# Applying the second attention of the last image in the first slots of the quantised layer

## The chip, the cores and the metric

One core of one Trainium2 chip runs the program. The metric is the device time of one execution in microseconds (us). The kernel before took 2363.99 us in the median of three runs (2362.68 to 2368.26).

## The reference, cut to what matters

Sixteen images of 96 channels and 56x56 pixels go through group norm and a convolution block with attention over channels and a two-matrix MLP; then comes a second, linear attention over the 3136 tokens of an image, and at last a quantised two-matrix layer over the tokens of the first 15 images (five groups of three). The last image ends with the second attention:

```python
x = x + _L0_conv_ref(_gn(x), ...)
t = _to_tokens(x)
t = t + _L1_attn_ref(_ln_t(t), ...)
t = t + _L1_ffn_ref(_ln_t(t), ...)
# in _L1_attn_ref: out = q @ (A - lambda * A), A = sum over the image's tokens of fk(k) fv(v)
# in _bitlinear: gs = n // NUM_GROUPS with n = 16 images, 5 groups: rows 15.. stay 0
```

The state A of an image needs all its tokens, so the attention can be applied only after its last tile has been through the first half.

## The kernel before, in words

An image is cut into seven tiles of 448 pixels (`T`), 112 tiles in all; a tile is a matrix of 97 rows (96 channels and their mean) by 448. The program has three blocks that follow each other, with a barrier of all engines between them: `setup`, `phase2` (the convolution block and the second attention) and `phase3` (the quantised layer). Each block is one list of instructions per engine, written out slot by slot: in slot s every engine works on several tiles, each at another step of the chain, and waits on semaphores for the others. Tiles between `phase2` and `phase3` go through HBM (`x4_d`, named ffn_stream).

In `phase2` the slots run to TT + LF - 1 = 122 (L616). The chain that touches the change is that of the second attention. The normalised tile goes into a ring `y3` of 11 tiles (L1110), the tile itself into a ring `x3` of 15 (L1127). Once an image's state is complete, two small matmuls and their copies make its matrix `mix1` (the steps of `e_step` and `e_link`, L966 to L982 and L1190 to L1197). Eleven slots (`LF`) after a tile's first step, in slot s = t + 11, PE applies `mix1` to the tile (L1393, a float32 matmul that the trace shows as two instructions), DVE adds the result and a bias to `x3` in place (L1142, semaphore `f_x4`), and SP stores it: to ffn_stream for the first 15 images (L730 and L731), to the output for the last (L728). PE's next apply waits for DVE's previous addition (`wait(pe, f_x4, t)`, L1392), since both use the one bank `x_ps`. The last image is tiles 105 to 111, so its applies stand in slots 116 to 122; in these slots no other work is left. At the end SP waits for all stores (L782), and then comes the barrier.

`phase3` works on 105 tiles (`GN`). In slot s ACT squares tile s (L1549), PE sums the squares over channels for tile s-1 (L1651), DVE clamps them (L1600), POOL raises them to the power -1/2 (L1526), PE spreads the roots for tile s-2 (L1693), DVE multiplies (L1629), ACT and POOL split the result into two float16 parts y_hi and y_lo (L1538, L1521), and PE multiplies tile s-4 by the first weights (`product1`, L1639 and L1640). In the first ten slots POOL also sets the rows of ones of y_hi (L1510). For the first 21 tiles product1 is run twice with the same operands (L1657 to L1659). SP first issues the loads of eight tiles (two DMAs each, L1476 and L1477) and of six tiles for the end of the chain (L1481), and then, slot by slot, the next loads and the stores. The results stand in a ring `g_o` of OR = 26 tiles, which ACT fills from slot 27 on (L1544).

Of the kernel before, what the change touches and what calls it, by code (L numbers as in the profile page):

```python
# [21 lines left out]
ALU = mybir.AluOpType  # L22
# [4 lines left out]
N = H * W  # L27
ROWS = 8
T = ROWS * W
# [28 lines left out]
Y3T = 11  # L58
# [66 lines left out]
def build(nc, inp, out):  # L125
# [20 lines left out]
    with top:  # L146
# [37 lines left out]
        st_ok, g_dve, g_pe, g_pow = (sem(top, n) for n in ("st_ok", "g_dve", "g_pe", "g_pow"))  # L184
        middle = ExitStack()
        with middle:
            pad = [sb(middle, f"pad{n}", [128, PAD, PAD]) for n in range(2)]
            y1 = sb(middle, "y1", [128, T])
            y2 = sb(middle, "mid_y", [128, T])
            y3 = sb(middle, "y3", [128, Y3T * T])  # L190
            yT = [sb(middle, f"yT{i}", [CH, NCH, CX]) for i in range(2)]
            with early:
                consts_early = sb(early, "consts_early", [128, packed.shape[1] - kept])
                setup(nc, d, packed, locals())
            phase2(nc, locals())
# [3 lines left out]
def setup(nc, d, packed, v):  # L199
# [3 lines left out]
    with ctx:  # L203
# [32 lines left out]
        x0 = [sb(ctx, f"x0_{a}", [128, N]) for a in range(3)]  # L236
# [269 lines left out]
def phase2(nc, v):  # L506
# [4 lines left out]

    const, sb, ps, sem = v["const"], v["sb"], v["ps"], v["sem"]
# [7 lines left out]
    XCR, XIR, X3T, RT = 17, 5, 15, 16  # L520
# [6 lines left out]
    with ctx:  # L527
# [11 lines left out]
        x3 = sb(ctx, "x3", [CM, X3T * T])  # L539
# [28 lines left out]
        mix1 = [sb(ctx, f"mix1_{i}", [CX, CM]) for i in range(2)]  # L568
# [28 lines left out]
        stored = [sem(ctx, f"p2_stored{k}") for k in range(TILES)]  # L597
# [10 lines left out]
        f_app, f_x4 = sem(ctx, "f_app"), sem(ctx, "f_x4")  # L608
# [7 lines left out]
        SLOTS = range(-FIRST_CONV - 6, TT + LF)  # L616
# [65 lines left out]
        with nc.Block() as block:  # L682
            @block.sync
            def _(sp):
# [37 lines left out]
                def store(t):  # L722
                    i, k = divmod(t, TILES)
                    sp.wait_ge(f_x4, t + 1)
                    if i > 0:
                        sp.wait_ge(stored[k], 32 * i)
                    if i == B - 1:
                        sp.dma_start(od[i][:, tile(k)], x3_t(slice(0, C), t)).then_inc(stored[k], 32)  # L728
                    else:
                        sp.dma_start(x4_d[i, 0:C, tile(k)], x3_t(slice(0, C), t)).then_inc(stored[k], 16)  # L730
                        sp.dma_start(x4_d[i, MEAN:CM, tile(k)], x3_t(slice(MEAN, CM), t)).then_inc(stored[k], 16)  # L731
# [49 lines left out]
                for k in range(TILES):  # L781
                    sp.wait_ge(stored[k], 32 * B)  # L782
# [613 lines left out]
def phase3(nc, v):  # L1396
# [14 lines left out]
    SQ = 7  # L1411
    ctx = ExitStack()
    with ctx:
# [12 lines left out]
        o = sb(ctx, "g_o", [C, OR, T])  # L1426
# [23 lines left out]

        def has(n):
            return 0 <= n < GN

# [17 lines left out]
        with nc.Block() as block:  # L1471
            @block.sync
            def _(sp):
# [11 lines left out]
                for n in range(FR):  # L1485
                    load_xf(n)
                for s in SLOTS:
# [4 lines left out]
                    if has(n):  # L1492
                        sp.wait_ge(s_fin, n + 1)
                        if n >= SQ:
                            sp.wait_ge(stored[n % SQ], 16 * (n // SQ))
                        i, t = divmod(n, TILES)
                        sp.dma_start(od[i][:, tile(t)], o[:, n % OR, :]).then_inc(stored[n % SQ], 16)
                        if has(n + FR):
                            load_xf(n + FR)
                for k in range(SQ):  # L1500
# [28 lines left out]
            def _(act):  # L1529
                ac = nc.scalar.activation  # L1530
                for s in SLOTS:
# [8 lines left out]
                    if has(n):  # L1540
                        wait(act, s_out, n + 1)
                        if n >= OR:
# [21 lines left out]
            def _(dve):  # L1564
# [25 lines left out]
                for s in SLOTS:  # L1590
                    n = s - P2 - 3
# [41 lines left out]
            def _(pe):  # L1633
# [9 lines left out]
                for s in SLOTS:  # L1643
                    n = s - 1
# [9 lines left out]
                    if has(n):  # L1654
                        wait(pe, s_ylo, n + 1)
                        wait(pe, s_top1, n - 1 if n < HEAD else n)
                        if n < HEAD:  # L1657
# [60 lines left out]
```

## Time and profile before

| | |
|---|---|
| median of three runs | 2363.99 us (2362.68 to 2368.26) |
| the profiled execution, its own time | 2359.69 us |
| its span, first to last instruction | 2357.8 us |
| PE busy, share of the span | 2080.4 us, 88% |
| DVE / ACT / POOL busy | 72% / 56% / 63% |
| mean granted clock of PE | 0.953 of full |

The profiled execution's own time is 1.9 us longer than its span, and 4.3 us below the median of the runs. A busy PE is not PE at its peak: matmuls are pipelined, their ends are modelled, and a matmul takes twice as long where the granted clock is 0.5. Times in rows are us from the start of the span. `phase2` begins at 70.0 us and `phase3` at 1747.4 us.

### The profile page before, as it was taken

How to read it: one execution, taken by the hardware profiler on the slowest of the kernel's cores; microseconds unless marked ns; L12 is line 12 of the kernel's file. 1: busy time of each engine (PE TensorE's matmuls, PEld its weight loads, DVE VectorE, ACT ScalarE, POOL GpSimd, SP SyncE). 2: the span in 40 equal slices, each digit the busy share in tenths (PEclk: the TensorE clock that was granted, in tenths of full speed). 3: DMA queues.
4: the chain of work that ended last, by engine and by line, in shares of the span. 5: the costliest groups of instructions: out<-in, count | busy, mean ns of one | idle time of the engine just before them, and what ended most of it. 6: DMA issues, size and time to landing. Idle time of an engine off the chain costs nothing. (4 is left out here: it accounts for less than half of the span.)

```text
span 2357.8 us, 38981 instructions
## 1 busy us (share of the span) xinstructions
PE 2080.4 (88%) x12012; PEld 1343.0 (57%) x12012; DVE 1693.4 (72%) x3131; ACT 1314.9 (56%) x1713; POOL 1474.7 (63%) x1195
## 2 busy tenths in 40 slices
PE   3275488999998999999999999999879999999984
PEld 2033355666665666666666666666546566666642
DVE  4684877677988767888765655654426679999988
ACT  0112245666655666665566666665503677777784
POOL 1354466767775767887765555544426788898952
PEclk9987599999999999999999999999959999999997
DMA  5555431133332223222111111111021112333335
GB/s 124 124 147 131 117 75 46 39 99 82 100 84 56 59 59 81 72 65 61 45 53 45 45 46 46 40 31 32 20 80 51 37 36 77 105 106 105 93 99 176
DMA packets 119523, 176.01 MB, mean 75 GB/s; under 512 B 25621, under 2 KB 118682, under 8 KB 118938
## 3 DMA queue, kind: packets, MB, share of 16 engines
q1 hardware_dynamic: 119322, 173.53, 27.2%
q8 instruction: 102, 1.67, 0.3%
q14 instruction: 99, 0.81, 0.1%
HBM read 116.24 MB, written 57.19 MB: 74 GB/s over the span
## 5 line engine op out<-in xcount | busy, mean ns | idle before, releaser
L1019 DVE SCALAR_TENSOR_TENSOR cv<-pad,taps,cv 128x448 f32<-128x448 f32 x392 | 306.0, 807 | 2.2
L1270 PE MATMUL hid_ps<-mid_y,up 98*128 98x448 f32 x672 | 287.1, 564 | 21.3 <-DVE mid_y L1062 19.1
L797 POOL TENSOR_TENSOR root<-var,consts 112x4 f32<-112x4 f32 x112 | 137.4, 1227 | 230.0 <-DVE var L1081 229.9
L1369 PE MATMUL yz_ps<-h,down 128*97 128x448 f32 x672 | 271.8, 540 | 0.0
L801 POOL TENSOR_TENSOR lo<-sq,hi 97x448 bf16<-97x448 f32 x112 | 115.8, 1034 | 170.5 <-ACT hi L879 170.5
L1160 PEld LDWEIGHTS x_ps<-consts,root 112*97 112x97 f32 x1344 | 167.4, 166 | 88.2 <-issue 62.2
L918 ACT ACTIVATE sq<-x 97x448 f32<-97x448 f32 x112 | 64.6, 577 | 262.7 <-DVE x L1127 262.7
L868 ACT ACTIVATE h<-hid_ps 128x1344 f32<-128x1344 f32 x112 | 144.6, 1291 | 118.5 <-PE hid_ps L1270 117.8
L1160 PE MATMUL x_ps<-consts,root 112*97 112x112 f32 x1344 | 192.8, 266 | 13.7 <-POOL root L815 9.4
L1516 POOL TENSOR_SCALAR g_h_cut<-g_h 128x448 f32<-128x448 f32 x105 | 145.0, 1381 | 86.1 <-ACT g_h L1558 83.5
L1526 POOL TENSOR_TENSOR g_root<-g_var,consts 112x4 f32<-112x4 f32 x105 | 191.3, 1822 | 2.7 <-DVE g_var L1600 2.6
L1270 PEld LDWEIGHTS hid_ps<-mid_y,up 98*128 98x128 f32 x672 | 121.9, 193 | 121.7 <-issue 88.2
L815 POOL TENSOR_TENSOR root<-var,consts 112x4 f32<-112x4 f32 x112 | 121.6, 1085 | 97.9 <-DVE var L1131 97.9
L1237 PEld LDWEIGHTS yz_ps<-qkv,y 98*112 98x112 f32 x896 | 147.4, 178 | 51.5 <-issue 47.7
L1610 DVE TENSOR_REDUCE g_top<-g_pre_ps 128x1 f32<-128x1344 f32 x95 | 147.8, 1556 | 34.7 <-PE g_pre_ps L1640 34.7
L1237 PE MATMUL yz_ps<-qkv,y 98*112 98x192 f32 x896 | 166.7, 329 | 4.9 <-DVE x L1127 4.6
L1127 DVE SCALAR_TENSOR_TENSOR x<-yz_ps,down_b,xin 97x448 f32<-97x448 f32 x112 | 76.5, 683 | 122.5 <-PE yz_ps L1369 120.8
L820 POOL TENSOR_TENSOR lo<-sq,hi 97x448 bf16<-97x448 f32 x112 | 155.2, 1385 | 6.8 <-ACT hi L920 4.8
L1369 PEld LDWEIGHTS yz_ps<-h,down 128*97 128x97 f32 x672 | 102.1, 164 | 96.2 <-issue 96.2
L1558 ACT ACTIVATE g_h<-g_hid_ps,g_scale 128x1344 f32<-128x1344 f32 x105 | 145.0, 1381 | 18.7 <-PE g_hid_ps L1640 14.3
L877 ACT ACTIVATE sq<-x 97x448 f32<-97x448 f32 x112 | 64.6, 577 | 160.9 <-DVE x L1088 160.9
L859 ACT ACT_TABLE_LOAD x111 | 142.4, 1283 | 2.0
(261 smaller groups left out, 5518.5 us busy)
## 6 DMA issues: line engine op xcount, KB each, us to landing
xb<-in_x SPq DMA_DIRECT2D x112, 168.0 KB, 3.5
xc<-conv_stream SPq DMA_DIRECT2D x112, 168.0 KB
xin<-in_x SPq DMA_DIRECT2D x112, 168.0 KB
ffn_stream<-x SPq DMA_DIRECT2D x105, 168.0 KB
g_x<-ffn_stream SPq DMA_DIRECT2D x105, 168.0 KB
g_xf<-ffn_stream SPq DMA_DIRECT2D x105, 168.0 KB, 2.7
out<-g_o SPq DMA_DIRECT2D x105, 168.0 KB, 2.5
sx<-in_x SPq DMA_DIRECT2D x252, 56.0 KB, 2.0
```

Source lines behind the costliest of these rows:

```text
L820: tt(lo3[:, :], sq3[:, :], hi3[:, :], ALU.subtract).then_inc(n3_lo, 1)
L859: ac(split(kv_e[:, :, :]), yz_ps[0:CH, :, 0:4 * C], ACT.Exp, bias=const("minus_one")).then_inc(kv_exp, 1)
L868: ac(h[:, :, :], hid_ps[:, :, 0:T], ACT.Gelu).then_inc(h_ok, 1)
L1019: ins = stt(o, src, taps[:, k, at_:at_ + 1], o, ALU.mult, ALU.add)
L1160: last = turn(x_ps[0:CM, chunk(j)], root[:, j:j + 1].to_broadcast([CH, CM]), ident[0:CH, 0:CH])
L1237: last = mm(yz_ps[0:CH, j // 2, 2 * C * (j % 2):2 * C * (j % 2 + 1)], y3_t(CX, t, CH * j, CH), qkv1[:, C:3 * C], start=True, stop=True)
L1270: last = mm(hid_ps[:, m, 0:T], up[:, 128 * m:128 * m + 128], y2[0:CX, :], start=True, stop=True)
L1369: last = mm(y_ps[0:CM, 0:T], down[:, m, :], h[:, m, :], start=(m == 0), stop=(m == HB - 1))
L1516: nc.gpsimd.tensor_scalar(h_cut[n % 2][:, :], h[n % 2][:, HB - 1, :], QCLIP, None, ALU.min).then_inc(s_hcut, 1)
L1526: tt(root[n % 2][:, :], var[n % 2][:, :], half, ALU.pow).then_inc(n_pw, 1)
L1558: ac(h[n % 2][:, :, :], hid_ps[:, :, 0:T], ACT.Gelu, scale=scale1[g % 2][:, 0:1]).then_inc(s_h, 1)
L1610: reduce(top1[:, (n // GT) % 2, n % GT:n % GT + 1], first_ps(n)[:, :, 0:T], axis=AX.XY, op=ALU.max, apply_absolute_value=True).then_inc(s_ ...
```

## The change

The slots of `phase2` end at LAST + LF - 1 = 115, with LAST = 105 the first tile of the last image. The seven applies of tiles 105 to 111 are issued in `phase3`: three in slot 0, one in each of slots 1 to 4, ahead of the other work of PE and DVE in the slot, into three banks of `phase3`'s `g_hid_ps` in turn. SP issues the seven output stores behind its first loads and ahead of its first slot. The rings `y3` and `x3` and the tile `y1` become parts of one tensor `lanes`, which is there to the end; in `setup` two of the three first input slabs (`x0`) lie in it, and in `phase3` the ring of results does. ACT waits for the seven stores before it writes its first result. `mix1` and three kinds of semaphores are moved to the outer level.

```diff
@@ -55,7 +55,9 @@
 PAD = H + 2
 PE_BANDS = 2
 FAR = -1e30
-Y3T = 11
+Y3T, X3T = 11, 15
+LANES = Y3T + X3T + 1
+LAST = (B - 1) * TILES
 G_DVE = ["aggr", "sq", "moment", "copy", "gsq", "gvar", "var", "shift"]
 
 
@@ -182,12 +184,16 @@
         rstd = sb(top, "rstd", [128, 3])
         shift = sb(top, "shift", [128, 3])
         st_ok, g_dve, g_pe, g_pow = (sem(top, n) for n in ("st_ok", "g_dve", "g_pe", "g_pow"))
+        lanes = sb(top, "lanes", [128, LANES * T])
+        y3, x3 = lanes[:, 0:Y3T * T], lanes[0:CM, Y3T * T:(Y3T + X3T) * T]
+        y1 = lanes[:, (Y3T + X3T) * T:]
+        mix1 = [sb(top, f"mix1_{i}", [CX, CM]) for i in range(2)]
+        f_app, f_x4 = sem(top, "f_app"), sem(top, "f_x4")
+        x4_stored = [sem(top, f"x4_stored{k}") for k in range(TILES)]
         middle = ExitStack()
         with middle:
             pad = [sb(middle, f"pad{n}", [128, PAD, PAD]) for n in range(2)]
-            y1 = sb(middle, "y1", [128, T])
             y2 = sb(middle, "mid_y", [128, T])
-            y3 = sb(middle, "y3", [128, Y3T * T])
             yT = [sb(middle, f"yT{i}", [CH, NCH, CX]) for i in range(2)]
             with early:
                 consts_early = sb(early, "consts_early", [128, packed.shape[1] - kept])
@@ -233,7 +239,7 @@
         n2 = sb(ctx, "n2", [C, HID])
         u2 = sb(ctx, "u2", [C, HID])
         w1T = sb(ctx, "w1T", [C, HID])
-        x0 = [sb(ctx, f"x0_{a}", [128, N]) for a in range(3)]
+        x0 = [v["lanes"][:, (Y3T + TILES * a) * T:(Y3T + TILES * a + TILES) * T] for a in range(2)] + [sb(ctx, "x0_2", [128, N])]
         acc = [ps(ctx, f"setup_ps{i}", [128, 512]) for i in range(8)]
         x0_in = sem(ctx, "x0_in")
         ones_set = sem(ctx, "ones_set")
@@ -517,7 +524,7 @@
     qkv1, q1T, proj1, proj1_b, one_less = v["qkv1"], v["q1T"], v["proj1"], v["proj1_b"], v["one_less"]
     TT = B * TILES
     LT, LG, LF = 12, 11, 11
-    XCR, XIR, X3T, RT = 17, 5, 15, 16
+    XCR, XIR, RT = 17, 5, 16
     SXR, XBR, S0R, UR, CR, MR = 3, 2, 4, 3, 2, 2
     BT = IB * TILES
     FIRST_CONV = 40
@@ -536,7 +543,7 @@
         mrow = [sb(ctx, f"mrow{n}", [IB, MR, T]) for n in range(2)]
         xc = sb(ctx, "xc", [CM, XCR * T])
         xin = sb(ctx, "xin", [CM, XIR * T])
-        x3 = sb(ctx, "x3", [CM, X3T * T])
+        x3, mix1 = v["x3"], v["mix1"]
         x1 = [sb(ctx, f"x1_{i}", [CM, T]) for i in range(2)]
         h = sb(ctx, "h", [128, HB, T])
         h_diag = h[:, :, :].rearrange("p m t -> p (m t)")[:, 0:9 * 128].rearrange("p (k c) -> p k c", c=128)
@@ -565,7 +572,6 @@
         mix0 = [sb(ctx, f"mix0_{i}", [CX, CM]) for i in range(2)]
         state = sb(ctx, "state", [C, C])
         state_proj = sb(ctx, "state_proj", [C, CM])
-        mix1 = [sb(ctx, f"mix1_{i}", [CX, CM]) for i in range(2)]
 
         hid_ps = ps(ctx, "hid_ps", [128, 3, 512])
         yz_ps = ps(ctx, "yz_ps", [128, 2, 512])
@@ -594,7 +600,6 @@
         tap = [sem(ctx, f"tap{n}") for n in range(2)]
         m_pe = [sem(ctx, f"m_pe{n}") for n in range(2)]
         m_act = [sem(ctx, f"m_act{n}") for n in range(2)]
-        stored = [sem(ctx, f"p2_stored{k}") for k in range(TILES)]
         diag_ok, c_pe = sem(ctx, "diag_ok"), sem(ctx, "c_pe")
         t_T, t_sq, t_sum, t_diff, t_var, t_pw, t_y, t_gram = (
             sem(ctx, f"t_{n}") for n in ("T", "sq", "sum", "diff", "var", "pw", "y", "gram"))
@@ -605,7 +610,7 @@
             sem(ctx, f"n3_{n}") for n in ("hi", "lo", "var", "cp", "pw", "bc", "y"))
         up_ok, h_ok, down_ok, x3_ok = (sem(ctx, n) for n in ("up_ok", "h_ok", "down_ok", "x3_ok"))
         kv_mm, kv_exp, kv_f, kv_state = (sem(ctx, n) for n in ("kv_mm", "kv_exp", "kv_f", "kv_state"))
-        f_app, f_x4 = sem(ctx, "f_app"), sem(ctx, "f_x4")
+        f_app, f_x4, stored = v["f_app"], v["f_x4"], v["x4_stored"]
         b_pe, b_dve, b_act, b_pool = (sem(ctx, f"b_{n}") for n in ("pe", "dve", "act", "pool"))
         e_pe, e_dve = sem(ctx, "e_pe"), sem(ctx, "e_dve")
 
@@ -613,7 +618,7 @@
         B_DVE = ["gram", "gw", "prod", "norms", "raw", "keyed", "logit", "nmax", "rsum", "attn", "proj", "mix"]
         E_PE = ["proj", "mix"]
         E_DVE = ["gauss", "state", "proj", "mix"]
-        SLOTS = range(-FIRST_CONV - 6, TT + LF)
+        SLOTS = range(-FIRST_CONV - 6, LAST + LF)
 
         def has(t):
             return 0 <= t < TT
@@ -724,11 +729,8 @@
                     sp.wait_ge(f_x4, t + 1)
                     if i > 0:
                         sp.wait_ge(stored[k], 32 * i)
-                    if i == B - 1:
-                        sp.dma_start(od[i][:, tile(k)], x3_t(slice(0, C), t)).then_inc(stored[k], 32)
-                    else:
-                        sp.dma_start(x4_d[i, 0:C, tile(k)], x3_t(slice(0, C), t)).then_inc(stored[k], 16)
-                        sp.dma_start(x4_d[i, MEAN:CM, tile(k)], x3_t(slice(MEAN, CM), t)).then_inc(stored[k], 16)
+                    sp.dma_start(x4_d[i, 0:C, tile(k)], x3_t(slice(0, C), t)).then_inc(stored[k], 16)
+                    sp.dma_start(x4_d[i, MEAN:CM, tile(k)], x3_t(slice(MEAN, CM), t)).then_inc(stored[k], 16)
 
                 for k in range(SXR):
                     load_stats(3 * TILES + k)
@@ -779,7 +781,7 @@
                     if has(s - LF):
                         store(s - LF)
                 for k in range(TILES):
-                    sp.wait_ge(stored[k], 32 * B)
+                    sp.wait_ge(stored[k], 32 * (B - 1))
 
             @block.gpsimd
             def _(pool):
@@ -1409,6 +1411,8 @@
     ONES = 3
     SLOTS = range(GN + P3 + 1)
     SQ = 7
+    lanes, mix1, proj1_b = v["lanes"], v["mix1"][(B - 1) % 2], v["proj1_b"]
+    assert OR <= LANES and TILES < P2
     ctx = ExitStack()
     with ctx:
         x4 = sb(ctx, "g_x4", [CM, XR, T])
@@ -1423,7 +1427,7 @@
         h_hi = [sb(ctx, f"g_h_hi{i}", [128, HB - 1, T], F16) for i in range(3)]
         h_lo = [sb(ctx, f"g_h_lo{i}", [128, HB - 1, T], F16) for i in range(2)]
         h_cut = [sb(ctx, f"g_h_cut{i}", [128, T]) for i in range(2)]
-        o = sb(ctx, "g_o", [C, OR, T])
+        o = lanes[0:C, 0:OR * T].rearrange("c (r t) -> c r t", t=T)
         top1 = sb(ctx, "g_top1", [128, 2, GT])
         top2 = sb(ctx, "g_top2", [C, 2, GT])
         gamma = sb(ctx, "gamma", [128, 2])
@@ -1448,8 +1452,22 @@
         s_cut, s_fin = (sem(ctx, f"g_{n}") for n in ("s_cut", "s_fin"))
         gam, gam_row, gam_top, gam_col, gam_s = (sem(ctx, f"gam_{n}") for n in ("part", "row", "top", "col", "scale"))
 
+        f_app, f_x4, x4_stored = v["f_app"], v["f_x4"], v["x4_stored"]
+
         def has(n):
             return 0 <= n < GN
+
+        def last_tiles(s):
+
+            return [k for k in (range(3) if s == 0 else [s + 2]) if k < TILES]
+
+        def last_x(k):
+            a = (Y3T + (LAST + k) % X3T) * T
+            return lanes[0:CM, a:a + T]
+
+        def last_y(k):
+            a = (LAST + k) % Y3T * T
+            return lanes[0:CX, a:a + T]
 
         def first_ps(n):
 
@@ -1484,6 +1502,9 @@
                     load_x4(n)
                 for n in range(FR):
                     load_xf(n)
+                for k in range(TILES):
+                    sp.wait_ge(f_x4, LAST + k + 1)
+                    sp.dma_start(od[B - 1][:, tile(k)], last_x(k)[0:C]).then_inc(x4_stored[k], 16)
                 for s in SLOTS:
                     if has(s - 2) and has(s - 2 + XR):
                         sp.wait_ge(n_y, s - 1)
@@ -1497,6 +1518,8 @@
                         sp.dma_start(od[i][:, tile(t)], o[:, n % OR, :]).then_inc(stored[n % SQ], 16)
                         if has(n + FR):
                             load_xf(n + FR)
+                for k in range(TILES):
+                    sp.wait_ge(x4_stored[k], 32 * (B - 1) + 16)
                 for k in range(SQ):
                     sp.wait_ge(stored[k], 16 * (GN // SQ))
 
@@ -1539,6 +1562,9 @@
                     n = s - P2 - 2
                     if has(n):
                         wait(act, s_out, n + 1)
+                        if n == 0:
+                            for k in range(TILES):
+                                act.wait_ge(x4_stored[k], 32 * (B - 1) + 16)
                         if n >= OR:
                             act.wait_ge(stored[(n - OR) % SQ], 16 * ((n - OR) // SQ + 1))
                         ac(o[:, n % OR, :], out_ps[0:C, 0:T], ACT.Identity, bias=b2[:, 0:1]).then_inc(s_o, 1)
@@ -1588,6 +1614,9 @@
                             ts(col, col, QB, None, ALU.mult).then_inc(gam_s, 1)
 
                 for s in SLOTS:
+                    for k in last_tiles(s):
+                        dve.wait_ge(f_app, LAST + k + 1)
+                        stt(last_x(k), hid_ps[0:CM, k % 3, 0:T], proj1_b[:, 0:1], last_x(k), ALU.add, ALU.add).then_inc(f_x4, 1)
                     n = s - P2 - 3
                     if has(n):
                         wait(dve, s_o, n + 1)
@@ -1641,6 +1670,10 @@
                     return last
 
                 for s in SLOTS:
+                    for k in last_tiles(s):
+                        if k >= 3:
+                            pe.wait_ge(f_x4, LAST + k - 2)
+                        mm(hid_ps[0:CM, k % 3, 0:T], mix1[:, :], last_y(k), start=True, stop=True).then_inc(f_app, 1)
                     n = s - 1
                     if has(n):
                         wait(pe, n_sq, n + 1)
@@ -1654,6 +1687,8 @@
                     if has(n):
                         wait(pe, s_ylo, n + 1)
                         wait(pe, s_top1, n - 1 if n < HEAD else n)
+                        if n == 1:
+                            pe.wait_ge(f_x4, LAST + TILES)
                         if n < HEAD:
                             product1(first_ps(n), n)
                         product1(first_ps(n), n).then_inc(s_pre, 1)
```

## Rows read from the trace of the kernel before

**Rows 1.** The page: PE's granted clock in 40 slices of the span, in tenths.
```profile
PEclk9987599999999999999999999999959999999997
```

**Rows 2.** Timeline, end of phase2: start, length, engine, line, work, [idle before, releaser].
```profile
1725.70 0.68 DVE L1142 SCALAR_TENSOR_TENSOR x<-x_ps,proj_b,x 97x448 f32<-97x448 f32 x1 [1.14 <-PE x_ps L1393]
...
1726.77 0.27 SPq L731 DMA_DIRECT2D ffn_stream<-x  x1
1744.25 0.68 DVE L1142 SCALAR_TENSOR_TENSOR x<-x_ps,proj_b,x 97x448 f32<-97x448 f32 x1 [1.97 <-PE x_ps L1393]
...
1747.43 0.33 SPq L1476 DMA_DIRECT2D g_x<-ffn_stream  x1
```

**Rows 3.** The line of the output stores: their lengths, first and last start.
```profile
L728 SPq DMA_DIRECT2D out<-x x7: 337/337/343, 1729.1 to 1745.0; - x7
```

**Rows 4.** SP's own waits, 1690 to 1760: total, times, longest (us).
```profile
SPq L782 <- DMA out<-x: 1.5, 1, 1.5
```

**Rows 5.** Stretches around the boundary: length, busy time (instructions) by engine, clock, DMA.
```profile
core 0: us, PE busy (x) PEld busy (x) DVE busy (x) ACT busy (x) POOL busy (x), PEclk, DMA share, GB/s
...
1726.40:1744.90 18.50, 12.47 (x14) 2.81 (x14) 4.75 (x7) 0.00 (x0) 0.00 (x0) 0.50 0.22 65
1744.90:1750.50 5.60, 0.00 (x0) 0.00 (x0) 0.04 (x1) 0.58 (x1) 2.42 (x2) 0.50 0.41 117
1750.50:1758.40 7.90, 7.55 (x40) 7.49 (x41) 1.73 (x5) 2.65 (x5) 5.61 (x6) 0.50 0.86 260
1758.40:1763.00 4.60, 4.60 (x14) 2.07 (x15) 0.16 (x1) 0.58 (x2) 4.40 (x5) 0.50 0.18 51
1763.10:1830.00 66.90, 66.90 (x475) 46.14 (x475) 43.12 (x60) 19.92 (x39) 41.96 (x42) 1.00 0.18 51
1834.90:1841.50 6.60, 6.60 (x21) 3.04 (x22) 2.27 (x5) 1.04 (x2) 2.00 (x2) 0.50 0.10 29
```

**Rows 6.** Timeline, first slots of phase3.
```profile
1750.51 1.66 PE L1651 MATMUL g_sm_ps<-consts,g_sq 97*112 97x1 f32 x8 [6.29 <-ACT g_sq L1549]
...
1752.20 0.16 DVE L1600 TENSOR_SCALAR g_var<-g_sm_ps 112x4 f32<-112x4 f32 x1 [7.26 <-PE g_sm_ps L1651]
...
1754.83 1.51 PE L1651 MATMUL g_sm_ps<-consts,g_sq 97*112 97x1 f32 x8
1754.87 1.01 POOL L1526 TENSOR_TENSOR g_root<-g_var,consts 112x4 f32<-112x4 f32 x1
...
1755.94 1.21 POOL L1510 MEMSET g_y_hi<- 32x1344 f16 x1
...
1757.04 1.51 PE L1651 MATMUL g_sm_ps<-consts,g_sq 97*112 97x1 f32 x8
1757.23 1.03 POOL L1521 TENSOR_TENSOR g_y_lo<-g_y,g_y_hi 97x448 f16<-97x448 f32 x1
...
1758.42 0.53 PE L1639 MATMUL g_pre_ps<-g_y_hi,w 100*128 100x448 f16 x1
```

**Rows 7.** Timeline of PE: the first product1 of the second and the third tile.
```profile
1764.08 0.35 PE L1639 MATMUL g_hid_ps<-g_y_hi,w 100*128 100x448 f16 x1
...
1767.48 0.35 PE L1639 MATMUL g_pre_ps<-g_y_hi,w 100*128 100x448 f16 x1
```

**Rows 8.** Timeline of PE: six float32 matmuls of 448 columns, at full and at half clock.
```profile
1702.31 2.42 PE L1369 MATMUL yz_ps<-h,down 128*97 128x448 f32 x6
...
383.63 4.22 PE L1270 MATMUL hid_ps<-mid_y,up 98*128 98x448 f32 x6 [4.54 <-DVE mid_y L1062]
```

**Rows 9.** Stretches early in phase2, columns as in rows 5.
```profile
298.90:308.90 10.00, 6.58 (x30) 2.94 (x30) 6.13 (x13) 4.84 (x8) 4.59 (x4) 1.00 0.19 46
309.10:312.30 3.20, 3.20 (x14) 2.46 (x13) 2.54 (x3) 0.00 (x0) 3.20 (x4) 0.50 0.11 37
384.20:387.40 3.20, 3.20 (x6) 1.55 (x5) 1.44 (x3) 0.00 (x0) 0.00 (x0) 0.50 0.00 0
387.60:398.00 10.40, 9.64 (x68) 6.77 (x67) 6.85 (x18) 4.39 (x8) 4.47 (x4) 1.00 0.09 20
```

## The prediction

> **What bounds the kernel now.** I read the slices of the granted clock first. Thirty-eight of 40 show 8 to 10 tenths; slice 30, where the two blocks meet, shows 5 [rows 1]. So I looked at that boundary in time. After tile 104 the end of `phase2` is a chain of two engines: DVE adds a tile, PE may then apply the next, DVE waits for it. From the addition of tile 104 (1725.70) to that of tile 111 (1744.25) there are seven such rounds in 18.55 us, 2.65 us each [rows 2]. In the whole stretch PE runs 14 instructions, DVE seven, ACT and POOL none, and the clock is at its lower level, 1.2 GHz [rows 5]. Nothing else is left to hide these rounds: they are the path. Then SP waits 1.5 us for the last output store [rows 4], and 2.4 us after that store's issue (1745.0) `phase3` issues its first load (1747.43) [rows 2, 3].
>
> `phase3` fills its pipeline for 11 us. PE has nothing until 1750.51, because tile 0 must be loaded and squared; then it works on small matmuls for four slots at the lower clock, nearly without a gap (7.55 of 7.90 us), and the first product1 starts at 1758.42 [rows 5, 6]. During it the clock goes up: half until 1763.0, full from 1763.1 on [rows 5]. From then on PE is busy all the time, and a slot takes 3.40 us (1764.08 to 1767.48) [rows 5, 7]. That is the state to which the two versions have to be compared: whoever starts the third product1 earlier at full clock has won that difference.
>
> **What the change removes.** The seven rounds go. The last two stores of `phase2` are then those of tile 104; the second is issued at 1726.77 instead of 1745.0 [rows 2, 3], 18.2 us earlier. I let the same 2.4 us pass from there to `phase3`. The nearest row is the store wait of 1.5 us [rows 4]; if the landing cost nothing the gain would be 1.5 us larger, and since the bytes are the same I give the other side 1 us. So `phase3` starts at about 1729.2, call it +0.
>
> **What it adds, and what hides it.** PE gets 14 instructions of 98x448 float32. Six such in a row take 2.42 us at full clock [rows 8], so a pair costs about 0.75 us back to back, and 1.5 us at half clock. Three pairs stand in slot 0, the fourth in slot 1 has nothing to wait for but DVE's first addition, long done: four pairs follow one another at once, 6.0 us at half clock. PE's idle time ahead of L1651 hides 3.1 us of it (1747.43 to 1750.51) [rows 2, 6]. What is not hidden depends on the clock.
>
> Rows first: six matmuls of this kind in a row, starting at 383.63, ran at half clock from 384.2 to 387.4, and from 387.6 on the clock was full [rows 8, 9]; product1, starting at 1758.42, had it full 4.7 us later [rows 5, 6]. The four pairs are a longer uninterrupted train than the first of these, so I let the clock rise at +4.7, the later of the two delays. Then three pairs are done at +4.6, the fourth at +5.4, and L1651 of tile 0 runs from +5.4 to +6.1; its clamp ends near +6.4. From here the fill hangs on POOL, not on PE: before, between the clamp (1752.36) and product1 stand two powers, two settings of ones and y_lo, 1.01 + 1.21 + 1.01 + 1.21 + 1.03 = 5.5 us, one behind the other [rows 6]. With 0.4 us of semaphores product1 of tile 0 starts at +12.3, where it was +11.0 (1758.42 less 1747.43). PE's three remaining pairs, 0.75 us each at full clock, stand beside POOL's 2.2 us per slot and cost nothing. But this product1 runs at full clock: tiles 0 to 2 follow at 3.40 us, the third starts at +19.1; before it was +20.05 (1767.48) [rows 7]. The fill gives back 0.95 us.
>
> The bounds of this term: if the clock rose at +3, the third product1 would start at +18.4 (1.65 us gained); if not before product1's own train, the price is that of the first rival below (up to 7.5 us lost). I take +0.95 because both rows on trains of the same length or shorter show the rise.
>
> On the other side stands a rule of the Trainium skill ("TensorE: Matmul & The Clock Gate", section "A second HAM failure mode: psum-queue depth-cycling"): a PE that idles briefly between groups of matmuls often enough makes the clock go back and forth between its levels. This case agrees in one place: full from 298.9 to 308.9 with PE busy 6.58 of 10 us, half again from 309.1 [rows 9]. By the rule the clock would be lost again in slots 2 to 4, and the sum would come out between mine and the first rival's; by the rows behind my term it is 19.1 us.
>
> The other edits, with what covers them:
> - DVE's seven additions, 0.68 us each [rows 2], 4.8 us in a stretch where DVE is busy 1.73 of 7.90 us [rows 5]: nothing. Uncovered it would be the 4.8 us.
> - SP's seven waits and stores stand ahead of its first slot, so the load of tile 8 is queued behind the seventh addition, about +12 plus seven issues of 0.34 us [rows 3], by +13 (it could not go before tile 0's multiply in slot 2 anyhow). ACT reads tile 8 in slot 8, after product1 of tile 3, that is past +22. Some 9 us of slack, so nothing; if it were late, ACT would wait by as much.
> - The seven stores, 168 KB each, now run beside the loads of the fill, when DMA is 0.86 busy [rows 5]; they are behind them in the queue. Nothing on the path; if they slowed the loads after tile 7, the same 9 us cover it.
> - PE waits for the seventh addition before product1 of tile 1 (+12.5 against +15.7), ACT for the stores in slot 27: nothing.
> - The shared tensor changes addresses only. The loads and statistics of `setup` are the same in number; nothing.
>
> **The sum.** 18.2 + 0.95 = 19.1 us against the profiled execution's own 2359.69 us gives 2340.6. The median of the runs shown is 4.3 us above that execution, so I forecast 2363.99 - 19.1 = 2344.9, 2345 rounded. A change of this kernel under 0.3% (7.1 us) can't be told from none; these are 0.8%.
>
> One thing I can't place: near 1835 to 1841.5, at the end of the first group, the clock is half for 6.6 us [rows 5]. Everything there comes 19 us earlier, and the dip may fail to come or come elsewhere; at twice the speed its work would take 3.3 us less. That belongs in the range, on both sides.
>
> **Rivals.**
> 1. *The clock stays low through the fill* (or falls back, the skill's rule above). Then the four pairs end at +6.1, three more add 4.5 us to four slots that PE already fills at half clock, product1 starts between +17.6 and +18.5, 6.6 to 7.5 us later than before, and raises the clock as before. Gain 18.2 - 6.7 = 11.5 us: 2352.5. For it: through the 18.5 us of the rounds the same matmuls, PE busy 12.47 us of it, left the clock down [rows 5]. Against: there a wait stands between any two, here four pairs stand together. Chance 0.22, falling back included.
> 2. *The boundary doesn't move.* Something other than the last store holds the barrier at the old place, and the applies are then extra work: between no gain and a few us. Against it: SP's only wait at the end is for the output store [rows 4], and nothing else is at work after 1726.4 but these rounds [rows 5]. 2361 or so; chance 0.05.
> 3. *Slower: the head of `phase3` stays at half clock.* Its slots are PE's: 3.40 us at full clock, where product1's twelve matmuls and the small ones would take twice that. If the new mixture in front keeps the clock from rising when product1 begins, each slot costs 3.3 us more; beyond (18.2 + 7.1) / 3.3, eight slots, the kernel is slower by a measurable amount. With 12 slots: 2363.99 - 18.2 + 39.6 = 2385. Against it: product1's own train raised the clock in 4.7 us from a start at half [rows 5], and the trains stay as they are. Chance 0.04.
>
> **How the numbers follow.** Forecast 0.69, rivals 0.22, 0.05 and 0.04. The forecast's own range is 2344.9 less 1.5 (landing) and 0.7 (a rise at +3), or more by 1 (landing), with the dip of 3.3 us on either side: 2339.4 to 2349.2. To hold 8 in 10 I take in the first rival's 2352.5 and leave out the other two: 2339 to 2354. Faster by over 0.3% is the forecast and the first rival, 0.91; within 0.3% is the second, 0.05; slower the third, 0.04.
>
> **What would show it.** In the profile after: `phase3`'s first load near 1729; four pairs of float32 matmuls on `g_hid_ps` behind each other on PE, the last about +5.4; the clock full by about +5 and no half level until the end of the first group; the first product1 near +12.3, the third near +19.1, 3.40 us apart; no wait of ACT for tile 8. The forecast is wrong in its first term if the first load is not between 1727.5 and 1730.5, in its second if the clock is half at the first product1, and altogether if the stretch from the third product1 to the end (590 us) has changed by more than the dip.

## The result, and the profile after

The changed kernel took 2351.24 us in the median of 20 runs (2342.26 to 2372.42), the kernel before 2365.85 (2357.34 to 2384.11) beside them; the ratio is 0.9952, with an interval of 0.9932 to 0.9972. A second set of 12 runs on another occasion gave 2358.94 against 2365.59, ratio 0.9983 (0.9951 to 1.0015). So by the medians it is faster by some 7 to 15 us, where 19.1 were forecast; the interval of the first set leaves out 1, that of the second doesn't. Both kernels scatter, the changed one a little more: the standard deviation of its 20 runs is 9.3 us, that of the 20 beside them 7.7.

The profiled execution took 2352.97 us, its span is 2351.1 us. On its page slice 30 of the granted clock shows 7 where it showed 5 [rows 1]:

```profile
PEclk9987579999999999999999999999979999999997
```

Its timeline across the boundary (to be read against [rows 2, 6, 7]; the line numbers have moved, L1142 is now L1144, L1476 is L1494, L1651 is L1684, L1639 is L1668, and L1676 is the apply in `phase3`):

```profile
1732.70 0.68 DVE L1144 SCALAR_TENSOR_TENSOR lanes<-x_ps,proj_b,lanes 97x448 f32<-97x448 f32 x1 [1.14 <-PE x_ps L1395]
...
1733.77 0.27 SPq L733 DMA_DIRECT2D ffn_stream<-lanes  x1
...
1735.86 0.32 SPq L1494 DMA_DIRECT2D g_x<-ffn_stream  x1
...
1735.90 6.17 PE L1676 MATMUL g_hid_ps<-lanes,mix 98*97 98x448 f32 x8 [3.30 <-PEq L687]
...
1741.91 0.86 PE L1684 MATMUL g_sm_ps<-consts,g_sq 97*112 97x1 f32 x8
...
1743.91 5.07 SPq L1507 DMA_DIRECT2D out<-lanes  x7
...
1748.92 0.56 PE L1668 MATMUL g_pre_ps<-g_y_hi,w 100*128 100x448 f16 x1 [0.32 <-POOL g_y_lo L1544]
...
1749.03 0.43 SPq L1494 DMA_DIRECT2D g_x<-ffn_stream  x1
...
1755.51 0.54 PE L1668 MATMUL g_hid_ps<-g_y_hi,w 100*128 100x448 f16 x1
...
1760.55 0.35 PE L1668 MATMUL g_pre_ps<-g_y_hi,w 100*128 100x448 f16 x1
```

The seven rounds are gone. SP's own waits (total, times, longest) have the last store of tile 104 where the last output store stood [rows 4]:

```profile
SPq L784 <- DMA ffn_stream<-lanes: 1.2, 1, 1.2
```

From the second store of tile 104 to `phase3`'s first load it is 2.1 us (1733.77 to 1735.86), where it was 20.7 (1726.77 to 1747.43) [rows 2]: 18.6 us removed, 18.2 forecast. Times with a plus count from `phase3`'s first load. The four pairs (the two PE instructions of an apply are a pair, and matmuls without a gap between them a train) follow one another from +0.04 to +6.2. The first product1 starts at +13.1, the second at +19.65, the third at +24.7; before it was +11.0, +16.65 and +20.05. The fill, which should have given back 0.95 us, costs 4.6. Its stretches show where (columns as in rows 5):

```profile
1735.90:1741.80 5.90, 5.90 (x8) 2.41 (x9) 2.05 (x3) 1.15 (x2) 2.38 (x2) 0.50 0.69 205
1742.00:1748.60 6.60, 6.31 (x47) 4.91 (x45) 4.43 (x9) 2.37 (x5) 5.21 (x5) 1.00 0.94 309
1748.80:1758.80 10.00, 9.88 (x33) 5.37 (x34) 2.23 (x4) 1.14 (x3) 7.73 (x9) 0.50 0.26 79
1759.00:1826.00 67.00, 65.20 (x460) 44.56 (x457) 42.72 (x59) 19.80 (x38) 40.76 (x41) 1.00 0.18 50
```

The clock rose on the pairs, at +6.0, and was lost at +12.8, just ahead of the first product1, for ten microseconds.

That explains the boundary, and not yet the span, which is 6.7 us shorter: the removed 18.6 less 4.6 would make 14. The other 7 us lie ahead of the boundary; the last store of tile 104 comes at 1733.8 instead of 1726.8. That part of the program is the same in both, but for the place of some buffers. Whether these 7 us belong to the change is the second question.

### The profile page after: what moved, and what is told of

It is laid out like the page before. It is cut to its first block and busy times, and to the rows that moved or that the text cites. A ratio compares the mean times of both kernels' runs of the same rounds, so it can differ in the third digit from the quotient of the medians.

```text
span 2351.1 us, 38970 instructions
## 1 busy us (share of the span) xinstructions
PE 2080.6 (88%) x12012; PEld 1344.1 (57%) x12012; DVE 1694.6 (72%) x3131; ACT 1315.1 (56%) x1713; POOL 1475.8 (63%) x1195
## 5 line engine op out<-in xcount | busy, mean ns | idle before, releaser
L1272 PE MATMUL hid_ps<-mid_y,up 98*128 98x448 f32 x672 | 289.5, 568 | 21.3 <-DVE mid_y L1064 19.1
L920 ACT ACTIVATE sq<-lanes 97x448 f32<-97x448 f32 x112 | 64.7, 578 | 264.2 <-DVE lanes L1129 264.2
L1162 PE MATMUL x_ps<-consts,root 112*97 112x112 f32 x1344 | 192.9, 266 | 13.2 <-POOL root L817 9.4
L1549 POOL TENSOR_TENSOR g_root<-g_var,consts 112x4 f32<-112x4 f32 x105 | 191.4, 1823 | 4.9 <-DVE g_var L1629 4.8
L1239 PEld LDWEIGHTS yz_ps<-qkv,lanes 98*112 98x112 f32 x896 | 147.4, 178 | 51.5 <-issue 47.6
L1639 DVE TENSOR_REDUCE g_top<-g_pre_ps 128x1 f32<-128x1344 f32 x95 | 147.9, 1557 | 35.3 <-PE g_pre_ps L1669 35.1
L1239 PE MATMUL yz_ps<-qkv,lanes 98*112 98x192 f32 x896 | 166.4, 329 | 4.9 <-DVE lanes L1129 4.6
L1129 DVE SCALAR_TENSOR_TENSOR lanes<-yz_ps,down_b,xin 97x448 f32<-97x448 f32 x112 | 76.6, 684 | 124.4 <-PE yz_ps L1371 120.7
L879 ACT ACTIVATE sq<-x 97x448 f32<-97x448 f32 x112 | 64.6, 577 | 161.5 <-DVE x L1090 161.5
```

What stands on the lines that cost most here:

```text
L1162: last = turn(x_ps[0:CM, chunk(j)], root[:, j:j + 1].to_broadcast([CH, CM]), ident[0:CH, 0:CH])
L1239: last = mm(yz_ps[0:CH, j // 2, 2 * C * (j % 2):2 * C * (j % 2 + 1)], y3_t(CX, t, CH * j, CH), qkv1[:, C:3 * C], start=True, stop=True)
L1272: last = mm(hid_ps[:, m, 0:T], up[:, 128 * m:128 * m + 128], y2[0:CX, :], start=True, stop=True)
L1549: tt(root[n % 2][:, :], var[n % 2][:, :], half, ALU.pow).then_inc(n_pw, 1)
L1639: reduce(top1[:, (n // GT) % 2, n % GT:n % GT + 1], first_ps(n)[:, :, 0:T], axis=AX.XY, op=ALU.max, apply_absolute_value=True).then_inc(s_ ...
```

## The experiments

"First load" is `phase3`'s first load, "phase3" the time from there to the end of the span (610.4 us before: 2357.8 less 1747.4). "Half" and "full" are the two levels of PE's granted clock, 1.2 and 2.4 GHz. Each run has one profiled execution, whose times and stretches are given; the medians are over all its executions.

**The two kernels again.** After, unchanged:

> The changed kernel once more. Two places are in question: the fill (first load of phase3 to the third product1), which took 24.7 us in the profile of after against 20.05 us before and 19.1 us forecast, and the part up to the last store of tile 104, which was 7.0 us longer than before. Theory 1 (fill): the clock rises on the four pairs and is lost again ahead of the first product1; where it rises early in the train (+3.4 to +5) it is kept and the fill takes 18.5 to 19.5 us, where it rises late (+6) it is lost again and the fill takes 21 to 26 us. Theory 2 (early part is slower by the change, in every execution, since the first slabs lie in the shared tensor): the last store of tile 104 is issued near 1733.8 again. Theory 3 (chance): that store comes anywhere from 1724 to 1734. Ratio to before: theory 1 and 3 together 0.992 to 0.996; theory 2 0.995 to 0.997.

```profile
1737.40:1743.40 6.00, 5.97 (x8) 2.44 (x9) 2.05 (x3) 1.15 (x2) 2.42 (x2) 0.50 0.70 206
1743.40:1755.20 11.80, 11.80 (x47) 9.00 (x46) 4.46 (x9) 2.66 (x5) 8.58 (x8) 0.50 0.58 188
1755.30:1778.40 23.10, 23.10 (x83) 13.48 (x83) 6.82 (x10) 3.13 (x6) 11.15 (x12) 0.50 0.16 46
1778.60:1839.00 60.40, 58.54 (x412) 39.92 (x410) 38.41 (x53) 17.71 (x34) 34.17 (x35) 1.00 0.18 50
```

These are the stretches of that execution (2365.6 us). The same train of four pairs did not raise the clock; the first product1 came at +17.8, and three and a half slots of product1 ran at half clock until +41.1. phase3 took 626.3 us. Nothing in my theory 1 held this case: it expected a lost clock to come back with the first product1, as it had before. The last store came at 1735.3. The ratio, 0.9983 (0.9951 to 1.0015), lies above what any of the theories gave.

Before, unchanged:

> The kernel before once more, for its spread. Theory 2: the second store of tile 104 is issued near 1726.8 again, as in the first profile. Theory 3: it differs by several us. Fill: 19 to 20.5 us in most executions, 24 where the clock misses the first product1 train; the clock stays half from about 1708 until that train in any case.

Store of tile 104 at 1728.0, first load at 1748.6, clock half until 15.6 us after it (15.7 in the first profile), third product1 at +20.06, phase3 610.4 us: the first execution over again. Its times in this set still run from 2356.5 to 2384.4.

**The removal alone.** The applies and their additions are left out, so the last image lacks its second attention; its seven stores stay, and go out without waiting for additions:

```diff
-            return [k for k in (range(3) if s == 0 else [s + 2]) if k < TILES]
+            return []
...
```

> The seven applies and additions are left out (the last image lacks its second attention); its stores and all else stay. This is the removal by itself. The boundary is as in after: first load of phase3 2.4 to 2.5 us after the last addition of phase2. The fill has no train, so the clock stays half until product1: first product1 at +11, third at +20 as before. Theory 1: time 18 to 19 us under before (ratio 0.992), the fill of after is what is missing there. Theory 2: 11 to 12 us under before (ratio 0.995), like after.

2352.67 us, ratio 0.9947 (0.9921 to 0.9974). The stretches:

```profile
1734.20:1745.00 10.80, 7.50 (x40) 7.45 (x41) 1.73 (x5) 3.18 (x6) 7.99 (x8) 0.50 0.80 245
1745.00:1761.50 16.50, 16.50 (x59) 9.44 (x59) 4.60 (x7) 2.71 (x6) 10.79 (x11) 0.50 0.32 103
1761.80:1826.00 64.20, 61.97 (x436) 42.27 (x435) 40.85 (x57) 18.76 (x36) 37.43 (x38) 1.00 0.17 50
```

The fill has no apply in it and the first product1 comes at +10.8, as before; and yet the clock stays half until +27.4, through two and a half product1 slots, and phase3 takes 616.2 us, 5.8 more than before. So a clock that stays down doesn't need the applies. Nearly the same work of PE, at the same distances from the first load, raised it at +15.7 before; the stores that now run beside the fill are the one thing added. Theory 1 missed this by those 5.8 us, and the time alone, which is theory 2's figure, would have misled.

**POOL's part of the fill.** One block of ones per slot:

```diff
-    ONES = 3
+    ONES = 1
```

> As after, but POOL sets one row block of ones per slot instead of three (1.2 us becomes about 0.4 us per slot, over 26 slots instead of ten). Tests whether the fill at full clock hangs on POOL. If so (theory 1): first product1 near +11 instead of +13.1, so soon behind the pairs that the clock is kept; third at +17.5 to +19, fill 2 to 6 us shorter than in after. If the fill hangs on PE alone: first product1 stays near +13, third at +19 to +25.

2348.06 us, ratio 0.9923 (0.9894 to 0.9952; the two longest, 2377.19 and 2378.79, are not in it), times from 2337.26 to 2378.79.

```profile
1733.10:1750.90 17.80, 17.78 (x54) 11.44 (x55) 6.51 (x12) 3.82 (x7) 7.40 (x10) 0.50 0.62 194
1750.90:1787.00 36.10, 36.10 (x130) 21.48 (x131) 11.26 (x16) 5.21 (x10) 13.58 (x17) 0.50 0.14 39
```

The profiled execution (2367.06) had the clock half through the fill and into the head of `phase3`, until +54.1, with the first product1 at +17.8 as in r1, where +11 was expected. PE was busy 17.78 of 17.80 us, so at half clock the fill hangs on PE, and this profile can't answer the question about POOL. The lowest time of all kernels is in this set.

**What costs, in one sum.** At half clock a slot of the head takes 6.56 us (+17.85 to +24.41 in r1), nearly twice the 3.40 us of [rows 7], so each microsecond at half after the first product1 costs about half a microsecond. Before, 4.7 us of it were paid. Then phase3 should be 610.4, plus the lateness of the first product1 against +11.0, plus (half-clock time after it - 4.7) / 2:

| execution | first product1 | half clock after it | by the sum | phase3 |
|---|---|---|---|---|
| after, first profile | +13.1 | 10.0 | 615.1 | 615.2 |
| r1, after | +17.8 | 23.2 | 626.5 | 626.3 |
| r3, no applies | +10.8 | 16.6 | 616.2 | 616.2 |
| r4, ones | +17.8 | 36.3 | 633.0 | 632.1 |
| r8, after | +12.3 | 0 | 609.4 | 609.7 |
| r9, long train alone | +16.7 | 16.6 | 622.1 | 622.1 |
| r11, after | +17.8 | 36.2 | 633.0 | 632.3 |

Two quantities, the lateness of the first product1 and the half clock after it, account for phase3 within 1 us. (r8 to r11 came later and were not used to find the sum.)

**A longer first train.** If interrupted trains are why the clock stays down, one long one must raise it:

```diff
-                        if n < HEAD:
+                        for _ in range(3 if n == 0 else n < HEAD):
                             product1(first_ps(n), n)
```

> As after, but product1 of the first tile is run four times instead of twice (24 matmuls in one train, 9.0 us at half clock). Theory 1b (what the four looks so far show: phase3 from its first load to the end took 610.4 us before, 615.2 and 626.4 in after, and the difference is the later first product1 plus half of the time that the clock stayed half after it, beyond the 4.7 us of before): a longer train raises the clock for certain, so the clock is full at latest 9 us after the first product1 begins, where it took 10 to 36 us; phase3 takes 611 to 620 us; the spread of the times shrinks by the 5 to 20 us that the late rises cost. Rival (the clock is kept down by something other than interrupted trains, e.g. by the time since its fall): it rises at +23 to +54 after the first load as before, phase3 takes 618 to 635 us.

```profile
1737.30:1743.80 6.50, 6.21 (x45) 4.81 (x44) 4.42 (x9) 2.36 (x5) 5.20 (x5) 1.00 0.95 302
1744.10:1750.60 6.50, 6.47 (x18) 2.71 (x19) 0.00 (x0) 0.00 (x0) 5.36 (x5) 0.50 0.32 97
1750.80:1822.00 71.20, 69.34 (x488) 47.35 (x486) 44.86 (x62) 20.85 (x40) 43.23 (x43) 1.00 0.18 50
```

The pairs raised the clock, it was lost at +12.9 as in the first profile of after, and came back at +19.7, 6.6 us into the train of 24 matmuls. phase3 took 615.8 us, the twelve added matmuls in it. The longest times are gone: 2340.72 to 2355.47, median 2348.75, ratio 0.9925 (0.9897 to 0.9954).

**A longer train in front, and no wait for POOL.** The applies of slot 0 twice, ones one block per slot:

```diff
+                        if s == 0:
+                            mm(hid_ps[0:CM, k % 3, 0:T], mix1[:, :], last_y(k), start=True, stop=True)
                         mm(hid_ps[0:CM, k % 3, 0:T], mix1[:, :], last_y(k), start=True, stop=True).then_inc(f_app, 1)
...
-    ONES = 3
+    ONES = 1
```

> As after, with POOL's ones one row block per slot, and each of the three applies of slot 0 issued twice (the second writes the same again), so that seven pairs, 10.5 us at half clock, stand in one train in slots 0 and 1. Theory 1b: the clock rises within 7 us of the train's start in every execution and, as POOL no longer stretches slots 1 to 4, stays full; first product1 at +13 to +15, third at +20 to +21.5, phase3 610 to 612 us; the whole 18 to 20 us under before, ratio 0.992, and a narrower spread. Rival (the train in front cannot raise the clock): half until +23 or later, phase3 over 618 us.

```profile
1730.70:1737.50 6.80, 6.80 (x10) 2.67 (x11) 1.19 (x2) 1.15 (x2) 0.89 (x2) 0.50 0.73 215
1737.70:1745.50 7.80, 7.80 (x52) 5.51 (x51) 4.92 (x10) 2.18 (x5) 4.57 (x6) 1.00 0.77 248
1745.50:1819.00 73.50, 71.27 (x499) 48.49 (x500) 45.62 (x66) 21.30 (x42) 52.66 (x65) 1.00 0.19 56
```

Full from +6.9 and kept, first product1 at +14.9, third at +21.7, phase3 612.0 us. Median 2346.31 (2344.14 to 2350.74), ratio 0.992 (0.9889 to 0.9951). Once more:

> The kernel of r6 once more, for its spread. Theory 1b: clock full by +7, kept, third product1 at +20 to +22, phase3 610.5 to 612.5 us, no time above 2356, ratio 0.990 to 0.994. If r6 was luck: the clock half until +20 or later, some times above 2360.

```profile
1735.50:1741.40 5.90, 5.85 (x8) 2.38 (x9) 0.68 (x1) 1.15 (x2) 0.93 (x2) 0.50 0.69 202
1741.60:1749.90 8.30, 8.30 (x53) 5.80 (x52) 5.65 (x11) 2.22 (x5) 4.62 (x6) 1.00 0.80 266
```

Full from +6.0 and kept, third product1 at +21.2, phase3 611.5; median 2349.22 (2343.95 to 2355.34), ratio 0.9925 (0.99 to 0.995). None of the 12 times of the two sets reaches 2356; of the 32 of after 17 do, up to 2372 and 2378. So this version is 0.8% faster than the kernel before, twice, and the long times of after are gone. Its medians are 2 to 13 us below those of after, but the two were not run beside each other in sets, and the intervals of their ratios overlap. The long train alone, with the ones as in after:

> As after, with each of the three applies of slot 0 issued twice, but POOL's ones three row blocks per slot as in after. Separates the two edits of r6. Theory 1b: the seven pairs raise the clock within 7 us in every execution; but slots 1 to 4 hang on POOL (first product1 near +15 to +17), PE idles between its groups there, and the clock is lost again in part of the executions. Then the spread is as wide as in after (standard deviation 8 to 10 us) and the median 2350 to 2360. If the train alone is enough: third product1 at +22 to +24, median 2347 to 2350, standard deviation under 5 us.

```profile
1733.20:1739.10 5.90, 5.85 (x8) 2.38 (x9) 0.68 (x1) 1.15 (x2) 2.42 (x2) 0.50 0.70 204
1739.30:1745.90 6.60, 6.55 (x39) 4.37 (x37) 4.38 (x9) 1.38 (x3) 3.04 (x3) 1.00 0.94 302
1746.10:1766.40 20.30, 20.26 (x72) 12.30 (x73) 5.91 (x9) 3.16 (x7) 13.24 (x13) 0.50 0.18 53
```

The clock rose at +6.0, but it was lost at +12.8 with the fill unfinished, and half until +33.3. Median 2357.73, ratio 0.9961 (0.9943 to 0.9979). The median is where expected; the spread is not as wide (2348.08 to 2362.33, a standard deviation of 4.1 us where 8 to 10 were expected). The two edits do different things by the times: with the ones alone (r4) the median is as low as with both, but the times reach 2379; with the train alone none is over 2363, but the median is 8 to 11 us higher. That the train raises the clock and the shorter POOL work lets product1 begin before it is lost fits this, and is argued from one profile of each edit alone. In r9 and r10 the clock rose at +6.0, when no more had run than the four pairs of after; only in r6, at +6.9, can the added pairs have had a part in it.

**The shared tensor alone**, on the kernel before, with the applies left in `phase2`:

```diff
-            y3 = sb(middle, "y3", [128, Y3T * T])
+        lanes = sb(top, "lanes", [128, LANES * T])
+        y3, x3 = lanes[:, 0:Y3T * T], lanes[0:CM, Y3T * T:(Y3T + X3T) * T]
...
```

> The kernel before with the shared tensor alone: rings, first slabs and results lie in it as after, but the seven applies stay in phase2. Theory 2 (the shared tensor slows the early part): the second store of tile 104 at 1731 to 1735 instead of 1726.8 and 1728.0, ratio 1.002 to 1.004. Theory 3 (that was chance): store anywhere from 1724 to 1736, ratio 0.999 to 1.001. Fill and head as before where the clock falls at the same distance from the first load (38.9 us ahead of it), that is full 15.6 us after it.

2364.83 against 2367.03, ratio 0.9979 (0.9953 to 1.0006); the store at 1729.6, phase3 610.1. The tensor costs nothing that can be measured. The store of tile 104 came at 1728.1 to 1735.3 in the other profiles of changed kernels, whose instructions up to there are the same, and at both ends of this in after itself: it moves by 7 us within one program. That the two profiles of the kernel before gave the two earliest values of all leaves a small systematic part open.

**After, two profiles more.**

> The changed kernel, a third look. Theory 1b: phase3 takes 590.4 us and the third product1's place (+18.5 to +20 where the train raised the clock for good), or more by half of the time at half clock after the first product1; the sum of the two terms accounts for it within 1 us. The second store of tile 104 between 1724 and 1736.

```profile
1732.10:1736.50 4.40, 4.33 (x6) 1.84 (x7) 1.37 (x2) 1.15 (x2) 2.43 (x2) 0.50 0.64 190
1736.60:1744.40 7.80, 7.19 (x49) 5.34 (x48) 5.31 (x11) 2.66 (x5) 5.53 (x6) 1.00 0.92 289
1744.40:1818.00 73.60, 71.37 (x498) 48.60 (x499) 45.30 (x64) 20.84 (x40) 48.62 (x48) 1.00 0.21 60
```

Here is the forecast itself: full from +4.4 (4.7 forecast) and kept, first product1 at +12.3 (12.3), third at +19.1 (19.1), phase3 609.7 us; 2343.69 us in all. Its timeline of POOL has the forecast's chain between the clamp and product1, one piece behind the other (L1549 the power, L1533 the ones, L1544 y_lo):

```profile
1738.59 1.01 POOL L1549 TENSOR_TENSOR g_root<-g_var,consts 112x4 f32<-112x4 f32 x1 [3.98 <-DVE g_var L1629]
1739.66 1.21 POOL L1533 MEMSET g_y_hi<- 32x1344 f16 x1
1740.95 1.01 POOL L1549 TENSOR_TENSOR g_root<-g_var,consts 112x4 f32<-112x4 f32 x1
1742.02 1.21 POOL L1533 MEMSET g_y_hi<- 32x1344 f16 x1
1743.31 1.04 POOL L1544 TENSOR_TENSOR g_y_lo<-g_y,g_y_hi 97x448 f16<-97x448 f32 x1
```

> The changed kernel, a fourth look. One of three cases: kept (as in r8: full by +5, third product1 near +19, phase3 609.5 to 610.5 us), lost again (as in the first profile of after: 613 to 617 us), never raised by the train (as in r1: over 618 us). In each the duration of phase3 is 610.4 us plus the lateness of the first product1 against +11.0, plus half of the time at half clock after it less half of 4.7 us, within 1 us.

```profile
1730.20:1736.40 6.20, 6.19 (x10) 2.56 (x10) 2.05 (x3) 1.16 (x2) 2.40 (x2) 0.50 0.69 211
1736.40:1748.00 11.60, 11.60 (x47) 8.89 (x46) 4.46 (x9) 2.66 (x5) 8.60 (x8) 0.50 0.57 185
1748.00:1784.00 36.00, 36.00 (x130) 21.49 (x131) 11.26 (x16) 5.21 (x10) 15.59 (x16) 0.50 0.13 39
1784.30:1838.00 53.70, 51.84 (x365) 35.28 (x362) 34.09 (x47) 15.63 (x30) 29.97 (x30) 1.00 0.17 50
```

And here the third case: never raised by the pairs, half until +54.1, phase3 632.3 us; 2364.40 us. Four profiles of one program gave 609.7, 615.2, 626.3 and 632.3 us for phase3. One with the removal alone gave 616.2.

## Why the prediction was right or wrong

**The removal** was right: seven rounds, 18.6 us against 18.2. The 0.3 us more (18.57 against 18.23) are the last store, from whose issue it takes 2.1 us to the next block instead of 2.4; they lie inside the bounds given. The sign set for this term was a bad one: the first load was to come between 1727.5 and 1730.5, and came at 1730.2 to 1737.4 in the four profiles, because the store ahead of it moves by 7 us from execution to execution; the time from the store to the load was 2.1 us in all four. With that the second rival, a boundary that doesn't move, is out.

**The fill** is the step that failed: "I let the clock rise at +4.7", with the clock kept from there, on which the term "The fill gives back 0.95 us" rests. It came out so in one profile of four (r8, 0.7 us given back in phase3). In one the clock rose and was lost again (4.8 us lost), in two it didn't rise on the four pairs at all (15.9 and 21.9 us lost). I had two rows in which a train raised the clock, and read them as what such a train does; they show what it can do. The mean of phase3 in the four profiles is 620.9 us, 10.5 more than in the first profile before, where I had 0.95 less. 18.6 less 10.5 leaves 8 us; the two sets of medians say 14.6 and 6.7. The 10.5 is rough: both profiled executions of the kernel before were 4 to 6 us below the medians of their sets, so its longer executions, up to 2384, are in no profile. That the first median, 2351.24, lies within the range given is partly luck: it is the middle of executions from 2342 to 2372, and the profiled one of that set, 1.7 us above it, is one in which the clock was lost again.

**The rest of phase3** held: from the third product1 to the end it took 590.4 us before, 590.5 in the first profile of after and 590.6 in r8, and the dip that I couldn't place came again, for some 7 us at the end of the first group, in both.

**The third rival's ground** failed with it. I held against it that product1's own train raises the clock in 4.7 us "and the trains stay as they are". They do stay, and in r3, with the fill of before, they needed 16.6 us. At half clock each train of twelve matmuls is followed by some 2 us of small ones, and in r3, r1 and r11 the clock stayed down for two and a half to five and a half slots. So the rival that was to be slower took part: 23.2 and 36.2 us at half clock after the first product1 in r1 and r11, three and a half to five and a half slots, short of the eight from which the kernel would be slower by a measurable amount. The first rival's 17.6 to 18.5 us for the first product1 at half clock was met (+17.8, in r1 and r11), its "raises the clock as before" was not; at 0.22 its half clock, with the falling back, had too little, as three profiles of four show one or the other.

**The rule of the Trainium skill** against the change ("TensorE: Matmul & The Clock Gate", section "A second HAM failure mode: psum-queue depth-cycling"), that idling between groups of matmuls makes the clock go back and forth, fits the first profile of after and r9: full from +6.0 to +12.8, then half. I gave the falling back less than its worth. That the idling was the cause is not shown: PE was busy 6.31 of the 6.60 us ahead of the loss, 6.55 of 6.60 in r9, and in r8 7.19 of 7.80, where the clock was kept. The same page of the Trainium skill says under "What's actually happening" that one kernel's number of slow matmuls differs from run to run. This case agrees: none of product1's trains was slow in r8, five and a half were in r11.

**What was costed at nothing** held. SP's load of tile 8 went out at +13.2 in the first profile of after (1749.03), forecast "by +13". ACT's waits there (engine, line, releaser: total, times, longest) name no load:

```profile
ACT g_y_hi L1561 <- DVE g_y L1658: 34.1, 12, 6.8
ACT g_sq L1575 <- PE g_sm_ps L1684: 3.1, 1, 3.1
```

The seven stores went out from 1743.9 to 1748.7 with nobody waiting, and the shared tensor moved nothing that can be measured (r7). The POOL chain as the limit of the fill at full clock is what r8 shows: 5.5 us of POOL's work behind each other, as forecast, and product1 0.05 us after its end.

## What to carry to other kernels

Here work moved from a tail into the fill of the next block was hidden only where the engine that took it got its full clock and kept it. So price the fill, and the slots behind it, at both clock levels, and give the lower one more than a rare chance. One profile that shows a train of matmuls raising the clock is one draw; profile the same program several times before a term rests on it, and set signs as distances between events, not as times from the start. Here, where the block starts at half clock, a longer train at its start together with less work of POOL ahead of the first product1 cost 1 to 2 us of phase3 against before and took the longest times away.

## What the runs showed of the hardware that was not expected

The same eight float32 matmuls, back to back from the first load on, raised the clock in two profiles of the changed kernel (at +4.4 and +6.0) and not in two others; of the two variants that leave them as they are, they did so in r5 and not in r4. Product1 trains of twelve matmuls, 4.5 us at half clock with 2 us of small matmuls between them, ran at half clock for 4.7 us in one place and 36 us in another. PE's busy share in the profile does not tell the cases apart: 6.31 of 6.60 us ahead of the loss at +12.8, 7.19 of 7.80 where the clock was kept, 36.00 of 36.00 where it stayed half. Which train succeeds, and why, is left open; what the runs show is that the clock rose during a train of seven pairs, or of 24 float16 matmuls, in each of the four profiles that had one, in two of them at a time when four pairs had not ended either.
